# Attention on one core: how many row maxima go into which iteration

**Profile.** How to read it: one execution, slowest core, us unless ns; L and a number is a source line. 1 busy time by engine, 2 the same in 40 slices (tenths; PEclk the granted TensorE clock), 3 DMA queues, 4 the chain that set the end, 5 groups by cost and what they waited for, 6 DMA issues and landing times.

```text
span 3114.6 us, 60714 instructions
## 1 busy us (share of the span) xinstructions
PE 3018.3 (97%) x22651; PEld 2060.0 (66%) x22672; DVE 1990.9 (64%) x4370; ACT 1684.0 (54%) x3501; POOL 1923.2 (62%) x1179
## 2 busy tenths in 40 slices
PE   7999699999999989999999999999999999999998
PEld 5676588888888846666666666666666666666654
DVE  7999733333333377767777777777777777777771
ACT  5666433333333326656666666666666566666665
POOL 0000022222222238989889889889898898898897
PEclk9999899999999969999999999999999999999999
DMA  6787551111111322213223123132132231331300
GB/s 246 271 297 285 215 203 51 27 54 54 54 54 42 49 41 39 49 22 52 40 36 48 33 38 54 28 44 47 25 49 42 36 48 29 41 53 25 46 11 15
DMA packets 255775, 225.34 MB, mean 72 GB/s; under 512 B 210171, under 2 KB 211195, under 8 KB 246300
## 3 DMA queue, kind: packets, MB, share of 16 engines
q1 hardware_dynamic: 255516, 221.90, 29.3%
HBM read 133.24 MB, written 88.08 MB: 71 GB/s over the span
## 4 chain that ended last, share of the span: by engine, by line
PE 60%; ACT 2%; DVE 1%; POOL 1%; issue 1%; POOLq 0%
PE st L1192 19%; PE mx L1173 16%; PE pv L1208 14%; PE misc L1231 3%; PE misc L1237 2%; ACT p L1322 1%; PE misc L1227 1%; PE st L1195 1%; PE misc L1220 1%; POOL acc L1439 1%; DVE pmax L1367 1%; PE misc L1244 1%; PE misc L1252 1%; PE misc L1253 0%; PE misc L1179 0%
## 5 line engine op out<-in xcount | busy, mean ns | idle before, releaser
L1322 ACT ACTIVATE p<-st 128x512 f32<-128x512 f32 (+3 forms) x2304 | 1143.6, 577 | 736.3 <-PE st L1192 562.0
L1367 DVE TENSOR_REDUCE pmax<-mx 128x1 f32<-128x512 f32 x1792 | 1155.6, 683 | 512.7 <-PE mx L1173 505.2
L1439 POOL TENSOR_TENSOR acc<-acc,p 128x1024 f32<-128x1024 f32 x544 | 1294.9, 2380 | 55.8 <-POOL acc L1439 25.1
L1192 PE MATMUL st<-cols 98*128 98x512 f32 (+3 forms) x2304 | 930.9, 411 | 7.2 <-ACT p L1322 6.5
L1173 PE MATMUL mx<-cols 96*128 96x512 f32 (+3 forms) x2304 | 921.0, 404 | 7.3 <-PEq L755 6.8
L1192 PEld LDWEIGHTS st<-cols 98*128 98x128 f32 x2304 | 436.2, 190 | 434.3 <-ACT p L1322 270.4
L1173 PEld LDWEIGHTS mx<-cols 96*128 96x128 f32 x2304 | 443.5, 193 | 113.5 <-DVE pmax L1367 42.4
L1208 PE MATMUL pv<-p,vh 128*32 128x512 f32 x3584 | 479.2, 607 | 0.0
L862 PE MATMUL gu<-m_x_hi,cols 128*128 128x512 f32 x1024 | 399.4, 390 | 20.1 <-DMA cols<-w_ternary 20.1
L863 PE MATMUL gu<-m_x_lo,cols 128*128 128x512 f32 x1024 | 399.1, 390 | 0.0
L917 POOL COPY sqa<-sq 128x512 f32<-128x512 f32 x8 | 4.9, 612 | 629.4 <-ACT sq L903 629.4
(11 more groups left out here) (126 smaller groups left out, 3501.8 us busy)
## 6 DMA issues: line engine op xcount, KB each, us to landing
cols<-qk_split SPq DMA_DIRECT2D x192, 256.0 KB, 4.6
qk_split<-e_hi SPq DMA_DIRECT2D x64, 256.0 KB, 2.7
qk_split<-e_lo SPq DMA_DIRECT2D x64, 256.0 KB, 3.2
wq<-w_mlp SPq DMA_DIRECT2D x8, 1536.0 KB, 8.2
w_ternary<-wqo SPq DMA_DIRECT2D x16, 768.0 KB, 5.7
xg<-x SPq DMA_DIRECT2D x8, 1024.0 KB, 9.2
v_tokens<-vt SPq DMA_DIRECT2D x32, 256.0 KB, 6.2
xn_split<-x_hi SPq DMA_DIRECT2D x8, 1024.0 KB, 7.2
```

Of the source, the lines that this page charges most:

```text
L1192: last = pe.matmul(bank[:, w], kst[b][0:ROWS + MROWS, kb * P:(kb + 1) * P], qst[b][0:ROWS + MROWS, g * G + w.start:(g + 1) * G], start=Tru ...
L1322: act.activation(pt[n % RING][:, j, w], st[(TPG * n + j) % BANKS][:, w], ACT.Exp, scale=SCALE).then_inc(p_ready, 1)
L1367: dve.reduce_max(pmax[k % 2][:, t, kc:kc + 1], mx[p % BANKS][:, :], axis=AX.X).then_inc(mx_read, 1)
L1439: own.step(pool.tensor_tensor(out, a, b, ALU.add))
```

**Old kernel.**

- median of 3 runs: 3116.77 us (3116.28 to 3116.85)
- the profiled execution, its own time: 3116.35 us
- its span: 3114.6 us
- TensorE busy: 3018.3 us (97%)
- GpSimd busy: 1923.2 us (62%)
- VectorE busy: 1990.9 us (64%)
- ScalarE busy: 1684.0 us (54%)
- mean granted TensorE clock: 0.984

**Task.**

```python
xn = layernorm(x)                       # x: 4096 tokens x 512
q, k, v = rope(split(xn @ w_qkv + b))   # 16 heads of 32
s = causal(q @ k.T / sqrt(32))
attention = softmax(s) @ v
x + attention + mlp(xn)                 # ternary weights
```

**Modification.** A table `due` now says how many maxima have been issued by the start of each iteration. The iteration behind a diagonal quad gets two fewer, the one that ends with a fold two more; where both hold it keeps four. `slots` spreads the maxima of an iteration over its four scores. Two are put behind scores 1 and 3; six are put as 1, 2, 1, 2. The code that derives the iteration in which a group's last maximum falls moves below this table unchanged. The order of the maxima is as before.

```diff
+    MOVED = 2
...
-    def coming(n):
-
-        return [p for p in range(AHEAD + TPG * n, AHEAD + TPG * (n + 1)) if p < len(chunks)]
...
+    due = [AHEAD]
+    for n in range(RUN):
+        fewer, more = n >= 1 and diagonal(n - 1), n in fold_after
+        due.append(due[-1] + TPG + MOVED * (more - fewer))
+
+    def coming(n):
+
+        return [p for p in range(due[n], due[n + 1]) if p < len(chunks)]
+
+    def slots(n):
+
+        ahead = coming(n)
+        return [ahead[len(ahead) * j // TPG:len(ahead) * (j + 1) // TPG] for j in range(TPG)]
...
             for n in range(RUN):
-                ahead = coming(n)
-                for j in range(TPG):
+                for j, ahead in enumerate(slots(n)):
                     if n + 1 < RUN:
                         scores(n + 1, j)
-                    if j < len(ahead):
-                        max_chunk(ahead[j])
+                    for p in ahead:
+                        max_chunk(p)
...
-                ahead = coming(n)
-                for j in range(TPG):
-                    if j < len(ahead):
-                        max_chunk(ahead[j])
-                        if ahead[j] - 1 in ends:
-                            group_max(ahead[j] - 1)
+                for j, ahead in enumerate(slots(n)):
+                    for p in ahead:
+                        max_chunk(p)
+                        if p - 1 in ends:
+                            group_max(p - 1)
...
-                if not ahead and len(chunks) - 1 in coming(n - 1):
+                if due[n] < len(chunks) <= due[n + 1]:
                     group_max(len(chunks) - 1)
```

More of the change, by code:

```diff
@@ L1029, in attend @@
     tail = [n for n in range(RUN) if diagonal(n) and n not in fold_after.values()]
+    due = [AHEAD]
[7 more added lines that the diff above has]
+        return [ahead[len(ahead) * j // TPG:len(ahead) * (j + 1) // TPG] for j in range(TPG)]
+    ended = {}
+    for n in range(RUN):
+        for p in coming(n):
+            if p in ends:
+                ended[n] = ends[p]
     def together(n):
```

**Estimate beforehand.** TensorE was taken to bound the attention stage. Gain 0.4 us, cost 0.7 us, net 0.3 us per group over about 125 groups gave 37 us, taken as 30 us: 3147 us, between 3090 and 3180.

**After the run.** Slower: a run takes 3.1% more time than it did.

| | before | after |
|---|---|---|
| median | 3116.81 us | 3213.16 us (3211.08 to 3213.35) |
| ratio | | 1.0308 (95% interval 1.029 to 1.0326) |
| profiled execution, its own time | 3116.35 us | 3213.13 us |
| TensorE busy | 3018.3 us | 3086.8 us |
| VectorE busy | 1990.9 us | 2004.7 us |

What follows compares the result with a forecast made beforehand.

Steps and rivals of the forecast that it cites:

- the wait for a bank in the fold's iteration: In the fold's iteration the sixth maximum needs the third's bank, still to be read by VectorE: 0.2 us, up to 0.4.
- the two engines behind the diagonal: Behind the diagonal VectorE holds the last maximum's bank (0.30 us idle) and ScalarE runs six exponentials in 3.07 us.
- Both terms of the sum: Per group, a gain of 0.4 us behind the diagonal and a cost of 0.7 us in the fold's iteration.
- What the fold's iteration costs: Two more maxima in the fold's iteration: 0.47 us of TensorE's work plus a wait for a bank, 0.7 us taken.
- TensorE has no stall in the fold's iteration: In the fold's iteration before the change, values start at 2036.49, on the heels of the last maximum, without a stall.
- What comes back behind the diagonal: Two maxima fewer behind the diagonal: values some 0.5 us earlier at one place, 0.3 at a milder one; 0.4 taken.
- How often: Over about 125 groups, 37 us; some groups with few quads have both counts in one iteration, so 30 us taken.
- The way to the other side: Behind the diagonal ScalarE only gets scores late: 0.8 us recovered, sixth maximum without wait, about 3080 us; faster given 0.2.

**Why the prediction was wrong.**

It named the direction, the wait for a bank in the fold's iteration and the two engines behind the diagonal, and 3147 us; the kernel took 3213.16, outside the range of 3090 to 3180. Both terms of the sum were mis-sized, and both to the same side.

The main cause of the 96 us is the iteration that ends with a fold. In 110 of them the two extra maxima cost 0.92 us each time, 100.8 us in all, and the iterations behind the diagonal gave back 10.2.

**What the fold's iteration costs: forecast 0.7 us, measured 0.92.** That was 0.47 us of TensorE's own work and 0.2, at places 0.4, for the sixth maximum, which needs the bank of the third. The work was sized about right: with VectorE's reads in that iteration cut to a quarter in both kernels, six maxima took 0.43 us more than four on average, and no load of a maximum there waited for VectorE. The wait was too small. With the cut the changed kernel took 3144.61 us, 69 less, 65 of them in the 110 iterations: bank waits of 0.59 us each. The kernel before took 3105.24 us with it, 12 less, though no maximum waited for a bank there: in two folds' iterations of a head the fold itself waited for VectorE to add the fold before it to the output. The prediction had said that TensorE has no stall in the fold's iteration, and missed this one; in the changed kernel it vanishes behind the later values. So 0.43 + 0.59 - 0.11 us gives the 0.92, within rounding. The sum had put the whole wait on the sixth and a bare 0.24 us behind it. At the place that was read the fourth, fifth and sixth all come in step with VectorE, the sixth's weights load 2.58 us into the iteration instead of the 2.48 that was worked out, and from there to the values it is 0.44 us: they start 3.02 us in, where 2.02 before the change and the forecast cost would have given 2.7.

**What comes back behind the diagonal: forecast 0.4 us, measured 0.09.** This step failed most. The prediction saw that two engines hold TensorE there, and that ScalarE alone would still hold it; but then it took one place, at which VectorE was the slower, as nearly the rule. Behind group 7, where group 6 begins, the two were nearly even: the iteration fell from 3.48 to 3.42 us with two maxima less, stayed at 3.48 with ScalarE's copy of the finished products left out, and fell to 2.94 only with both. At the place that was read it fell by 0.25, where 0.5 was expected. There too each step behind the awaited exponential was counted at its bare length: the exponential ends about 1.66 us into the iteration, the last score's weights load at 1.77, and the score, a maximum and the turned row of maxima behind them took another 0.78 us, not 0.58. That two holds stand side by side is shown by leaving out ScalarE's copy of the products. Without it the kernel before took 3108.61 us, only 7 less, as VectorE's reads took over (what the maxima's loads waited for them rose from 25.4 to 52.3 us); the changed kernel took 3172.39 us, 41 less. Over all 111 iterations that lost two maxima, taking away either hold alone gave 9 or 10 us; both together gave 50. A third hold was not seen: in 32 of the 111 TensorE also turns the fold of the iteration before, waits for ScalarE to have copied it, and takes 3.32 to 3.33 us whichever of the others is taken away.

**How often: forecast about 125 with a discount, measured 110.** In 16 more iterations both counts met and cancelled, as was said. 110 x 0.92 - 111 x 0.09 = 91 us, and all other iterations of the stage add 4 us.

**The way to the other side** was that ScalarE is late only because TensorE, stuck behind VectorE, hands it scores late. It did not happen: at the place read, ScalarE's six exponentials begin 0.12 to 0.13 us into the iteration and take 3.07 us with two maxima as with four.

My first explanation after the result fell as well. I held that one iteration further from the diagonal TensorE sets the pace, so that two maxima less would give the full 0.47 us. With the two taken from there the kernel took 3193.99 us instead of the 3171 expected, and those iterations became 0.18 us shorter in 63 plain cases. Of the 19 us gained on the changed kernel, 11 came from iterations with a fold, as the two counts met in another 16 of them. The fourth score waits there for the first exponential, and the maxima between the scores fill that wait. As TensorE's own work two maxima cost 0.43 us where they are added to a full iteration, and give 0.1 to 0.2 where they are taken out.

Nor is it enough to move the extra maxima out of VectorE's way. Placed behind the values they waited for no bank, but the kernel still took 3186.09 us, since there the pair cost 0.81 us at the place read, 0.34 more than its own work, and 0.68 on average.

The Trainium skill, page "TensorEngine Tiling (Array Packing)", section "Key Properties", says that changing the tiling mode drains TensorE. The trace agrees as far as it goes: values and fold use 32 columns of weights and the maxima 128, and with maxima between values and fold the fold's weights no longer loaded early under the values: 1.66 us behind the values' start instead of 0.45. What part of the 0.34 us is a drain is not shown.

Busy shares hid all this. The windows view of the iteration behind the diagonal quad in the kernel before, whose columns are busy us (and instructions) of TensorE's matmuls, its weight loads, VectorE, ScalarE and GpSimd, then clock and DMA, reads

```profile
2082.72:2086.52 3.80, 3.80 (x20) 1.48 (x18) 3.80 (x10) 3.24 (x8) 2.97 (x2) 1.00 0.00 0
```

so TensorE looks busy for all of 3.80 us, though its loads waited for VectorE and ScalarE in it. The Trainium skill warns of this in "Perfetto Trace Analysis", section "Identifying the Most-Contended Engine": the busy share of the matmuls does not tell how near TensorE is to its limit. Here the weight loads' row, 1.48 us of 3.80, and the 3.80 us of VectorE told more.

**What to carry to other kernels.**

Before work is moved from a stalled stretch to a full one, count every engine that holds the stalled one: where two hold it side by side, easing one gives nearly nothing, here 0.09 us per iteration where the place that takes the work paid 0.92. A product that another engine must read costs more than its own length where it is bunched: with three banks, the fourth to sixth of six came at the reader's pace, 0.5 to 0.6 us apart, not at the writer's 0.24. Average an iteration over all its kind before sizing a gain; one place in the timeline promised 0.5, itself gave 0.25, and the mean was 0.09.

**What the runs showed of the hardware that was not expected.**

Two maxima of 0.24 us each took 0.81 us between the values and the fold, where products of 128 and of 32 columns of weights follow one another. And removing a maximum from between two scores freed hardly any time, as the fourth score, which shares its bank with the first, must wait for the first exponential: begun 0.53 to 0.54 us into the iteration, it let the fourth score go at 1.18 to 1.19 us in all 63 plain iterations that lost two maxima.
